# A fused transformer stack: who adds the two rotation products of queries and keys

**Profiler page.** One profiled execution on the slowest core, in us unless ns is written; L12 is line 12 of the kernel. 1 busy time (PEld: TensorE's weight loads), 2 busy tenths in 40 slices (PEclk: granted clock), 3 DMA queues, 4 the chain that ended last, 5 costly groups with the idle time before them and its releaser, 6 DMA issues.

```text
span 4044.9 us, 54754 instructions
## 1 busy us (share of the span) xinstructions
PE 3319.2 (82%) x20027; PEld 2126.4 (53%) x20027; DVE 2196.2 (54%) x5410; ACT 2096.8 (52%) x4342; POOL 623.7 (15%) x414
## 2 busy tenths in 40 slices
PE   6999999998766688787887887878858888278888
PEld 4666666665444355464664654645623333056665
DVE  3666666564333574664755646647546664733332
ACT  3545545453344365665674665656625666143333
POOL 1000000000000341432423414324211110000000
PEclk8999999998887798898988989989878998687788
DMA  2000000000000000000000000000012110000000
GB/s 59 13 7 9 13 7 13 7 7 12 26 17 9 28 1 22 7 17 12 1 17 12 1 19 9 17 14 1 1 23 34 27 26 1 14 19 3 3 1 27
DMA packets 41583, 55.59 MB, mean 14 GB/s; under 512 B 6652, under 2 KB 35080, under 8 KB 40424
## 3 DMA queue, kind: packets, MB, share of 16 engines
q1 hardware_dynamic: 41032, 51.64, 4.9%
q10 hardware_dynamic: 288, 0.46, 0.1%
HBM read 41.41 MB, written 0.52 MB: 10 GB/s over the span
## 4 chain that ended last, share of the span: by engine, by line
PE 37%; DVE 13%; ACT 11%; issue 6%; POOL 1%; SPq 0%; ACTq 0%; DMA 0%; DVEq 0%; POOLq 0%
PE psum L1975 3%; ACT shared L2415 3%; PE psum L1283 3%; PE psum L283 3%; PE psum L263 2%; DVE shared L2221 2%; PE psum L2017 2%; PE psum L2041 2%; ACT shared L2401 2%; PE psum L2053 2%; PE psum L1231 2%; PE psum L1996 2%; PE psum L2031 1%; PE psum L1242 1%; PE psum L273 1%
## 5 line engine op out<-in xcount | busy, mean ns | idle before, releaser
L2415 ACT ACTIVATE shared<-shared 128x128 f32<-128x128 f32 (+1 forms) x768 | 380.6, 498 | 113.7 <-DVE shared L2255 113.3
L1903 POOL TENSOR_TENSOR shared<-shared 128x1024 f32<-128x1024 f32 x96 | 225.7, 2351 | 1001.2 <-DVE shared L2221 1001.2
L2250 DVE CUSTOM_DVE_ANT_0 shared<-psum,const 128x128 f32<-128x128 f32 (+1 forms) x768 | 204.2, 303 | 295.9 <-PE psum L2033 279.6
L845 ACT ACTIVATE shared<-psum 128x512 f32<-128x512 f32 (+1 forms) x256 | 139.8, 546 | 370.0 <-PE psum L656 370.0
L2424 ACT ACTIVATE shared<-psum 128x384 f32<-128x384 f32 x384 | 186.0, 484 | 279.4 <-PE psum L2041 279.1
L742 DVE CUSTOM_DVE_ANT_0 shared<-psum,shared 128x1024 f32<-128x1024 f32 (+1 forms) x256 | 243.3, 987 | 130.3 <-PE psum L636 128.4
L1380 DVE TENSOR_REDUCE shared<-psum 128x1 f32<-128x1024 f32 (+1 forms) x256 | 243.4, 986 | 99.5 <-PE psum L1231 95.7
L1473 ACT ACTIVATE shared<-psum 128x512 f32<-128x512 f32 (+1 forms) x448 | 228.5, 568 | 96.8 <-PE psum L1242 96.4
L636 PE MATMUL psum<-shared 64*128 64x512 f32 (+1 forms) x1024 | 253.1, 532 | 12.7 <-DVE shared L735 11.7
L1975 PE MATMUL psum<-shared 128*128 128x512 f32 x384 | 229.1, 728 | 41.1 <-DVE shared L2221 34.8
L656 PE MATMUL psum<-ident,shared 128*128 128x128 f32 (+1 forms) x1664 | 243.7, 282 | 11.6 <-DVE shared L757 10.9
(11 more groups left out here) (326 smaller groups left out, 7151.2 us busy)
## 6 DMA issues: line engine op xcount, KB each, us to landing
shared<-in_lqkv SPq DMA_DIRECT2D x6, 1536.0 KB, 6.8
shared<-shared SPq DMA_DIRECT2D x366, 25.0 KB
shared<-in_w SPq DMA_DIRECT2D x32, 193.0 KB, 2.4
shared<-in_mask_i SPq DMA_DIRECT2D x4, 800.5 KB, 4.1
shared<-in_ctx SPq DMA_DIRECT2D x4, 768.0 KB
shared<-in_lwo SPq DMA_DIRECT2D x6, 512.0 KB, 4.1
shared<-in_w1e SPq DMA_DIRECT2D x18, 129.0 KB, 2.1
shared<-in_w2e SPq DMA_DIRECT2D x18, 128.0 KB, 2.2
```

The lines of the kernel that those rows point to most:

```text
L1903: pool.tensor_tensor(k.qk_tok[:, x], k.rot1[:, x], k.rot2[:, x], ALU.add).then_inc(k.l_added, 1)
L2415: out = act.activation(k.l_probs[:, h % 4, o:o + w], k.l_masked[:, h % 4, c:c + w], ACT.Exp, bias=k.l_nmax[:, h % 4, t:t + 1], scale=k.l_r ...
```

**Timings so far.**

| | before |
|---|---|
| median of 3 runs | 4036.47 us (4035.7 to 4042.62) |
| profiled execution, its own time | 4046.65 us |
| its span | 4044.9 us |
| TensorE matmul busy | 3319.2 us (82%) |
| VectorE busy | 2196.2 us (54%) |
| ScalarE busy | 2096.8 us (52%) |
| GpSimd busy | 623.7 us (15%) |
| GpSimd adds of the rotation products (L1903) | 96 x 2351 ns, 225.7 us |
| idle time of ScalarE ahead of the exponentials (L2415), released by VectorE L2255 | 113.3 us |
| mean granted TensorE clock | 0.893 of full speed |

**Reference program.**

```python
DEPTH, HEADS, DIM_HEAD, WINDOW, QK_SCALE = 6, 16, 64, 32, 8.0

def rotate_half(x):
    x1, x2 = jnp.split(x, 2, -1)
    return jnp.concatenate([-x2, x1], -1)

def attn_layer(x, Wqkv, qs, ksc, Wo):
    qkv = x @ Wqkv
    q, k, v = jnp.split(qkv, 3, -1)
    q, k, v = (sh(q), sh(k), sh(v))              # 16 heads of 64
    q = l2norm(q) * qs
    k = l2norm(k) * ksc
    q = q * cos * scale + rotate_half(q) * sin * scale
    k = k * cos * inv + rotate_half(k) * sin * inv
    out = local_attention(q, k, v)               # windows of 32, softmax over 64 keys at most
    return out.transpose(0, 2, 1, 3).reshape(b, n, INNER) @ Wo
```

**Change tried.** The two waits and the add leave the GpSimd program and stand in VectorE's, directly behind the second half of the sine product. VectorE waits for that product's own semaphore ahead of the add, since the add reads what was just written. The semaphore l_added is now raised by VectorE, and gets its starting value there.

```diff
@@ setup_gpsimd
-    for sem in (k.l_rn, k.l_added, k.a_fill):
+    for sem in (k.l_rn, k.a_fill):
@@ setup_vector
-                k.l_res, k.l_taken, k.l_norm, k.l_fres, k.l_qh, k.l_sum, k.a_taken, k.a_odd, k.a_q, k.a_o):
+                k.l_res, k.l_taken, k.l_norm, k.l_fres, k.l_qh, k.l_sum, k.l_added, k.a_taken, k.a_odd, k.a_q, k.a_o):
@@ l1f_gpsimd, rotated
-        for x in range(2):
-            pool.wait_ge(k.l_rot, b * 2 + (x + 1) + FREE)
-            if n or t:
-                last = tr_at(n, 0, x, 1) if t else tr_at(n - 1, 1, x, 1)
-                pool.wait_ge(k.l_tr_psum, i * L_TR + (last + 1) + FREE)
-            pool.tensor_tensor(k.qk_tok[:, x], k.rot1[:, x], k.rot2[:, x], ALU.add).then_inc(k.l_added, 1)
@@ l1f_vector, rotated
             if 1 in products:
                 out.then_inc(k.l_rot, 1)
+                dve.wait_ge(k.l_rot, b * 2 + (x + 1) + FREE)
+                if n or t:
+                    last = tr_at(n, 0, x, 1) if t else tr_at(n - 1, 1, x, 1)
+                    dve.wait_ge(k.l_tr_psum, i * L_TR + (last + 1) + FREE)
+                dve.tensor_tensor(k.qk_tok[:, x], k.rot1[:, x], k.rot2[:, x], ALU.add).then_inc(k.l_added, 1)
```

**Predicted.** In the local attention layers no engine alone sets the pace; VectorE counts by when it hands the next maximum to ScalarE. Gains of 16 us less losses of 6 and 6 leave 4 us: 4032 us, range 4018 to 4050.

**Outcome.** Run time went down by 0.67%.

With the change the kernel takes 4010.14 us (median of 6 runs, 4002.05 to 4016.65), against 4037.09 us (6 runs, 4026.48 to 4042.62): the ratio is 0.9933, with a 95% interval of 0.9919 to 0.9946, so about 27 us faster. The range of the prediction (4018 to 4050) does not hold it. Taken again later, the same kernel took 4015.39 us against 4036.41 (ratio 0.9947, 0.9929 to 0.9965). Over both occasions the median is 4014.1 us in 12 runs, against 4037.0 us in the 36 timed runs of the kernel before that stand beside all the experiments: 23 us.

What follows compares the result with a forecast made beforehand.

Steps and rivals of the forecast that it cites:

- The hold: Local attention layers: while a GpSimd add of 2.35 us runs, no VectorE operation with its operands in SBUF finishes.
- the two operations that the prediction counts: Scaling behind the maximum (mean 426 ns) and small operation behind the sum of squares (446 ns), losing about 92 and 23 us.
- some 0.3 us earlier: Scaling behind the maximum, 3 of 4 adds of 18 sequences: ends some 0.3 us earlier, 54 x 0.3 = 16 us gained.
- The fourth add: Add with a division ahead of the maximum: held until 2.4 us before, now about 2.75, 18 x 0.35 = 6 us lost.
- The tails of the layers: Add, sum and small operation in the tails take 2.7 us against 2.45: 24 x 0.25 = 6 us lost.
- the busy times nearly cancel: VectorE: 96 adds of 1.22 us bring 117 us, against 115 us of holding removed.
- all of it lies on the path: Condition on the summed terms: 4 us gained if all of it lies on the path.
- both large terms: VectorE in local attention layers: the removed hold of 2.4 us and the added adds of 1.2 us, let cancel.
- the terms of the prediction: With neither hold nor add on VectorE: 54 x 1.6 + 18 x 1.1 + 24 x 1.2 = 135 us less than before.
- The strongest way to the slower side: Maximum frees score banks 1.2 us later; where TensorE waits, in a third of 72 steady places, ends near 4061 us.

**Why the prediction was wrong.**

The main cause of the gain of 27 us (4037.09 to 4010.14) is that VectorE no longer stands still while GpSimd adds. With the adds on GpSimd (2.35 us each) the small scaling behind the masked maximum ended with the add, 2.45 us behind the products; with the add of 1.23 us on VectorE ahead of it, it ends 1.91 us behind them. This is 0.54 us at three of the four adds of a sequence, and the time from that head to the next is shorter by just that (7.25 to 6.72, 4.79 to 4.25, 3.66 to 3.12 us, medians); at the fourth 0.29 us are lost. Three sequences in each of six layers are prepared between heads in this way: (3 x 0.54 - 0.29) x 18 = 24 us. Moving only the adds that stand between the heads took 4004.05 us against 4036.7, so all of the gain is made there.

Not all of the 24 us arrive, and not all of the 27 are accounted for. In the means of two traces each those 18 sequences took 19.3 us less (962.0 to 942.7). The four steps at the adds took 27.6 us less in the mean, as half clock at the first of them fell too, and the step from head 5 to 6, without an add, took 6.5 us more (4.91 and 4.90 us in the mean before, 5.27 and 5.26 with the change).

The hold was read rightly for the two operations that the prediction counts, and stated too widely. The trace of before has the scaling at 0.16 us, or, in all 72 cases beside an add, at 1.13 to 1.97 us, and each of the 72 ends within 0.03 us of the GpSimd add. All 24 small operations beside an add took 1.29 to 1.31 us in place of 0.17. With the change none of the 384 scalings is over 168 ns. But the prediction said that no operation of VectorE with its operands in SBUF finishes while an add runs, and the 24 sums of squares that ran beside an add, from SBUF to SBUF, took 1.21 us as all others do. The Trainium skill, under "SBUF — State Buffer", section "SBUF: two separate sides", says that VectorE and GpSimd share a port pair under an exclusive lock: of a VectorE operation with two SBUF inputs and a GpSimd operation that reads SBUF, the one that starts first keeps the pair for its whole instruction and the other is fully blocked. For the adds and the scaling, which has two SBUF inputs, the trace agrees: 2029.01 + 2.35 = 2031.36 us, and the held scaling ends at 2031.38.

The step that failed is the size of one term: "some 0.3 us earlier; that is 3 of 4 adds of 18 sequences, 54 x 0.3 = 16 us". It measured 0.54 us, 54 x 0.54 = 29 us. It was put together from 1.24 for the add, 0.6 for the two maxima and 0.2 for the scaling, 2.04 us, taken from "about 2.4" and the remainder of 0.36 rounded down once more. The trace has 0.03 us of waiting, 1.14 from the start of the add to the start of the maximum (the records of neighbours on VectorE overlap: the add starts at 1958.85 and takes 1.23, the maximum starts at 1959.99), 0.58 for the maxima and 0.16 for the scaling: 1.91, off 2.45. Five small roundings, all in the direction of less gain, on the difference of two terms that nearly cancel. 13 us were lost there. With them the forecast would have been about 4019 us, at the very edge of its range; the measured 4010.14 us lie 9 us lower still, and no one term of the sum accounts for these 9.

The fourth add, with a division ahead of the maximum, was forecast to lose 0.35 us, 6 us in all. It loses 0.29, 5 us: right.

The tails of the layers were forecast to lose 24 x 0.25 = 6 us. The small operation behind the sum of squares ends 0.13 us later (2.59 against 2.46 us), and the five tails between layers take 3.8 us more in the means of two traces each (298.9 and 300.0 against 296.2 and 295.1), half clock included: as work on the path the term was too high. As a result it was too low: with the tail adds alone on VectorE the kernel took 4051.76 us against 4036.41, with a mean granted clock of 0.8916 against 0.8944. In its trace one step between heads that the edit does not touch, from head 5 to 6, takes 5.32 us in the mean against 4.91 and 4.90, 7.5 us in 18 sequences.

That the busy times nearly cancel (117 us added, 115 of holding gone) was about right and said nothing. The 115 us came from a window with 83 of the 96 small operations and 348 of the 384 scalings; over all layers the scaling fell from 167.8 to 62.4 us and the small operation from 43.7 to 16.8, 132 us in all, while the add brought 117.7. What counted is the order in which they stand. That "all of it lies on the path" was assumed for both large terms. With almost no add on either engine the kernel took 3960.32 us, 76 us below before, where the terms of the prediction sum to 135; putting the add on VectorE costs 50 us from there, and a second one behind it 114 us. Only the difference, 0.54 us at a place where VectorE was late in either kernel, came through whole.

The strongest way to the slower side, TensorE waiting for score banks that the maximum frees 1.2 us later, did not happen: the score matmuls wait for the maximum for 5.3 us in all, and did for 5.7.

One contribution was not in the prediction at all. The granted clock of TensorE rose from 0.8944 in the mean (36 runs) to 0.8990 (12 runs); in those 18 sequences the time at 1.2 GHz, the lower of the two levels, fell from 119 and 137 us in two traces to 103 and 107. What TensorE did ahead of them changed too: its idle stretches of over 1 us in these sequences went from 75 and 74 to 62 and 62, and their sum from 125 and 123 to 96 and 96 us. In the timeline around a held scaling it was idle for 2.40 us from 2031.3 us, and from 2034.5 its granted clock was 1.2 GHz for 6.8 us; with the change it was idle for 1.87 us at that place, and there the half clock still followed. So shorter idle times do not end the half clock at each place. The Trainium skill ("TensorE: Matmul & The Clock Gate", "Part 1: The HAM clock gate") says that the clock is gated by how busy the array was recently, half rate being the resting state; shorter idle times with a higher clock agree with it. Among the runs of one and the same kernel a clock higher by 0.001 goes with 2.3 us less (slope over 68 runs of six kernels, each around its own mean), so 0.0046 would go with 11 us, an estimate. That is no second cause to be added to the 24 us: in those sequences both are in the same measured 19 us. In the last sequence of a layer, where no add stands, the half clock did not fall: 93 and 103 us in the six of them with the change, against 92 and 83. How much of the 27 us is clock is left open, and so is why the two parts alone (29 us gained and 14 lost by the ratios, 33 and 15 by the medians) sum to 15 to 17 and not to the 21 to 27 of both together.

**What to carry to other kernels.**

Where two engines exclude each other, do not compare the durations but the moment at which the slower order hands on: an operation moved onto the held engine may cost less than the hold even though it stands in the same queue. When a forecast is the small difference of two large terms, take each time from start to start out of one timeline, without rounding, and multiply only then; a tenth of a microsecond at 54 places is 5 us. And do not compare the spans of two profiled executions outside the stretch that was changed: identical code differed by 15 us there.

**What was not expected of the hardware.**

GpSimd's power operation reads and writes SBUF too, as the add does, and holds nothing that could be seen. In the kernel before, with the power at work from 2007.12 to 2010.03 us, the same scaling takes its normal time (timeline of GpSimd and VectorE):

```profile
2007.12 2.91 POOL L1906 TENSOR_TENSOR shared<-shared,minus_half 128x16 f32<-128x16 f32 x1 [1.44 <-DVE shared L2233]
...
2007.64 0.17 DVE L2255 SCALAR_TENSOR_TENSOR shared<-shared 128x2 f32<-128x2 f32 x1
...
2008.34 0.16 DVE L2255 SCALAR_TENSOR_TENSOR shared<-shared 128x2 f32<-128x2 f32 x1
```

In that trace 72 scalings and 30 key scalings (128 x 1024, both inputs in SBUF too) ran beside a power; the scalings took 160 to 166 ns and the key scalings 1.21 to 1.23 us. With the change the powers still take 278 us, and no instance of the scaling is longer than 168 ns. The same section of the Trainium skill on the two sides of SBUF ("SBUF — State Buffer", "SBUF: two separate sides") has the lock kept for the whole instruction, and by that the power would hold VectorE as well; the measurement decides, and it says that an operation of 2.9 us on 16 columns does not hold VectorE as one of 2.35 us on 1024 columns does. Which of the two differences between them matters, the columns or the operation, no run here shows.

Nor are all operations of VectorE held beside the add. Beside the one that began at 2003.32 us ran the division's product and the masked maximum, which take one input from PSUM:

```profile
2003.39 0.69 DVE L2262 TENSOR_TENSOR shared<-psum,shared 128x512 f32<-128x512 f32 x1
...
2004.00 0.28 DVE L2250 CUSTOM_DVE_ANT_0 shared<-psum,const 128x128 f32<-128x128 f32 x1
```

All 96 instances of that product took 690 to 692 ns, the 18 beside an add among them. And the sum of squares, with its only input in SBUF, took 1207 to 1210 ns in the 24 cases beside an add, within the 1203 to 1210 of all 96.
